# One block from routing to collection, first queries loaded early, value gathers moved, and expert biases as a one-hot product

## The chip, the cores and the metric

The kernel runs on one core of one Trainium2 chip. The metric is device time in microseconds (us) for one execution; lower is better. The engines run side by side and meet at semaphores: TensorE (PE, matrix products and transposes into PSUM), VectorE (DVE), ScalarE (ACT), GpSimd (POOL), and SyncE (SP), which here issues most transfers. Sixteen DMA engines carry them between device memory and on-chip SBUF.

## What is computed

Four layers work on x of 32 sequences x 32 positions x 512 (1024 tokens). Layer 1, which the change touches, is grouped-query attention over a paged cache followed by a mixture of eight experts, one expert for each token:

```python
q = rope(rmsnorm(x @ Wq.T)); k = rope(rmsnorm(x @ Wk.T)); v = x @ Wv.T      # 32 query heads, 8 key heads, D = 128
kc, vc = k_cache[block_table], v_cache[block_table]                         # 16 pages of 32 per sequence
probs  = softmax(where(valid, q @ concat(kc, k).T * SCALE, -1e30))
c      = (probs @ concat(vc, v)) @ Wo.T
gates  = softmax(c @ gate_w.T + gate_b); selected = argmax(gates, -1)
out    = sum over j of where(selected == j, c @ expert_w[j].T + expert_b[j], 0)
x      = x + out
```

Layer 0 (a convolution and a gated network) comes before it, layers 2 and 3 (low-rank products and a ternary gated network) after it.

## The kernel before

The program is a row of blocks. In a block each engine runs its own list; a block ends when all engines have, and the next begins then. The order inside a list is the order in which the code is written. A `run_steps` or `unit_steps` loop peels its first rounds and runs the others in a hardware loop.

**Projection** (`project_phase`). Token tiles of 128 times weight groups of 512 columns. Ten groups are queries and keys: they are normalised and rotated with the tables `rope_c` and `rope_s` (both in the buffer `rope`), transposed, and stored by SP in `qk_scr` in device memory. The last two groups are values: for 16 tiles ACT copies the sums into `q_vs` (two buffers) and SP stores them in `v_scr` (L944). SP then waits for all stores (`stored`, `v_stored`), which ends the block. Meanwhile `cache.load_keys` and `cache.load_values` bring the cached pages of sequence 0.

**Attention** (`attention_phase`). A unit is one key head of one sequence: 32 x 8 = 256 units. Products in three passes want each operand as a high and a low part. For a unit ACT makes the high part of the keys (`high_keys`, L1326) and of the queries (`high_queries`, L1335), DVE the low parts (`low_keys`, L1389; `low_queries`, L1395); PE scores (`a_sc`); DVE masks and takes the maximum (L1407); ACT exponentiates; POOL normalises (`a_pn`, L1292); PE transposes and mixes with the values (`a_oo`). SP's `load(b, s)` issues the new key page and the queries of a sequence (L1246, L1248), the 16 cached key pages (L1156) and the new values (L1255). The cached values come by gathers from POOL (L1167), four for a sequence: for sequence 1 ahead of the units, for later ones behind units 4 to 7 of the sequence before.

**Output projection** fills `xt` (tokens by features), which is the experts' input.

**Routing and experts** (`expert_phase`). PE transposes eight tiles of `xt` through two PSUM buffers `px`, copied out by ACT (even tiles) and DVE (odd tiles), and multiplies each by the gate weights (L1694, L1700). From the logits DVE works out, in a chain of small steps, the selection `sel`, each token's slot and each slot tile's expert; tokens are sorted by expert into 15 tiles of 128 slots. POOL scatters the token rows to `x_slots` (L1866). SP loads the weights of slot tiles 0 and 1 (L1657) as soon as the tiles are known, then rows 0, and, once PE has folded the layer-2 weights (`p_fold`, L1718 to L1724, whose operand shares a buffer with rows 1), rows 1, and the biases of all experts in every partition (L1683, into `xt`). For each slot tile ACT and DVE/POOL split weights and rows, PE makes 12 products (`e_py`), DVE adds the expert's bias (`add_bias`, L1826) and POOL stores the rows in `y_slots` (L1878).

**Collection** (`collect_phase`), a block of its own: POOL gathers each token's row from `y_slots` (L1904), PE transposes (L1916), DVE adds to the residual (L1924), ACT and DVE/POOL split the result for the next layer.

## Time and profile before

| | us |
|---|---|
| median of 3 runs | 1754.73 (1754.27 to 1755.84) |
| profiled execution, device time | 1757.58 |
| profiled execution, span in the trace | 1755.5 |
| PE busy | 1618.2 |
| DVE, ACT, POOL busy | 1149.6, 867.9, 669.5 |

Times in the trace count from the span's start. Busy time is that of instructions that work on data; what an engine waited for is inferred from semaphores. The granted clock (PEclk) is the share of TensorE's full 2.4 GHz: 0.50 is 1.2 GHz. PE's instructions overlap, so starts tell more than durations.

### The profile page before, as it was taken

To read this page: it belongs to the slowest core of one execution; us is meant where nothing else is said; L and a number is where in the kernel's file an instruction comes from. 1 tells how busy PE (TensorE), PEld (TensorE's weight loads), DVE (VectorE), ACT (ScalarE), POOL (GpSimd) and SP (SyncE) were. 2 spreads that over 40 slices of the span, in tenths; PEclk is the share of its full clock that TensorE was granted. 3 is DMA by queue.
4 is the path that set the end of the run, shared out by engine and by line. 5 is a ranking of instruction groups with operands and counts; after the bars stand their busy time and mean duration, and the time that the engine had idled before them with its cause. 6 is when DMAs were issued, how large, how long until landed. Compare 5 with 4: busy or idle time off the path is not lost. (4 is left out here: it accounts for less than half of the span.)

```text
span 1755.5 us, 34386 instructions
## 1 busy us (share of the span) xinstructions
PE 1618.2 (92%) x9904; PEld 1418.4 (81%) x9904; DVE 1149.6 (65%) x2924; ACT 867.9 (49%) x2027; POOL 669.5 (38%) x677
## 2 busy tenths in 40 slices
PE   4899897999999799999999999999899986779988
PEld 3788685888887699999999999998788874557767
DVE  6344547999993488888888888876644525652763
ACT  2211114554553599999999999987111114421110
POOL 0122125655653255555555555553322215540000
PEclk9899998999999899999999999999899978979999
DMA  4511255334433588788888888876554449720112
GB/s 157 198 48 48 83 169 192 116 119 126 131 109 134 184 262 299 265 278 298 284 269 283 292 290 266 285 258 191 175 144 136 126 157 331 291 73 25 60 48 90
DMA packets 222561, 319.97 MB, mean 182 GB/s; under 512 B 19906, under 2 KB 164962, under 8 KB 220452
## 3 DMA queue, kind: packets, MB, share of 16 engines
q1 hardware_dynamic: 201588, 243.97, 42.7%
q0 software_dynamic: 20912, 75.25, 12.7%
q8 instruction: 32, 0.52, 0.1%
q14 instruction: 29, 0.24, 0.0%
HBM read 265.06 MB, written 54.02 MB: 182 GB/s over the span
## 5 line engine op out<-in xcount | busy, mean ns | idle before, releaser
L1292 POOL TENSOR_SCALAR a_pn<-a_pr,a_rc 128x544 f32<-128x544 f32 x256 | 196.9, 769 | 277.5 <-DVE a_rc L1416 272.3
L1474 PE MATMUL a_oo<-a_ptm,a_vb 128*128 128x128 f32 x2048 | 271.5, 275 | 4.0 <-DMA a_vb<-in_v_rows,a_vidx 2.0
L1474 PEld LDWEIGHTS a_oo<-a_ptm,a_vb 128*128 128x128 f32 x2048 | 253.4, 191 | 7.8 <-issue 5.5
L1407 DVE CUSTOM_DVE_ANT_0 a_sm<-a_sc,a_mask 128x544 f32<-128x544 f32 x256 | 185.5, 724 | 53.1 <-PE a_sc L122 48.0
L1343 ACT ACTIVATE a_pr<-a_sm,a_mx 128x544 f32<-128x544 f32 x256 | 192.3, 751 | 53.6 <-DVE a_mx L1407 51.2
L1389 DVE TENSOR_TENSOR a_kl<-a_kb,a_kh 128x544 fp32r<-128x544 f32 x256 | 186.1, 727 | 0.5 <-ACT a_kh L1326 0.5
L120 PE MATMUL a_sc<-a_kh,xh 128*128 128x256 f32 (+1 forms) x512 | 169.6, 331 | 10.6 <-DVE a_kl L1389 10.6
L1326 ACT ACTIVATE a_kh<-a_kb 128x544 fp32r<-128x544 f32 x256 | 166.7, 652 | 0.0
L120 PE MATMUL q_acc<-q_wh,xh 128*128 128x512 f32 x384 | 159.4, 415 | 5.0 <-DVE q_wl L1046 4.2
L1460 PE MATMUL a_tpm<-ident_sb,a_pn 128*128 128x128 f32 x1024 | 154.2, 273 | 1.9 <-DVE a_ptn L1372 1.5
L122 PE MATMUL q_acc<-q_wh,xl 128*128 128x512 f32 x384 | 152.3, 397 | 0.0
L121 PE MATMUL q_acc<-q_wl,xh 128*128 128x512 f32 x384 | 152.1, 396 | 0.0
L1310 ACT ACTIVATE a_ptm<-a_tpm 128x512 f32<-128x512 f32 x256 | 150.5, 588 | 1.4 <-PE a_tpn L1461 1.3
L121 PE MATMUL a_sc<-a_kl,xh 128*128 128x256 f32 (+1 forms) x512 | 148.3, 290 | 0.0
L122 PE MATMUL a_sc<-a_kh,xh 128*128 128x256 f32 (+1 forms) x512 | 148.1, 289 | 0.0
L1167 POOL DMA_INDIRECT a_vb<-in_v_rows,a_vidx x128 | 133.1, 1040 | 25.9 <-issue 24.1
L971 POOL TENSOR_TENSOR q_qr<-q_qc,q_qs 128x512 f32<-128x512 f32 x80 | 103.5, 1294 | 102.5 <-PE q_tp L1118 76.7
L1460 PEld LDWEIGHTS a_tpm<-ident_sb,a_pn 128*128 128x128 f32 x1024 | 120.8, 142 | 2.4 <-issue 1.7
L120 PE MATMUL wo_acc<-slots_hi,wo_mh 128*128 128x512 f32 x256 | 102.7, 401 | 8.1 <-POOL slots_lo L533 8.1
L120 PEld LDWEIGHTS a_sc<-a_kh,xh 128*128 128x128 f32 x512 | 98.0, 191 | 14.6 <-DVE a_kl L1389 11.4
L533 POOL TENSOR_TENSOR slots_lo<-slots_raw,slots_hi 128x512 fp32r<-128x512 f32 x32 | 50.5, 1577 | 136.8 <-ACT slots_hi L529 136.8
L121 PE MATMUL wo_acc<-slots_lo,wo_mh 128*128 128x512 f32 x256 | 102.2, 399 | 0.0
(312 smaller groups left out, 3797.5 us busy)
## 6 DMA issues: line engine op xcount, KB each, us to landing
a_kb<-in_kT_pages SPq DMA_DIRECT2D x512, 128.0 KB, 4.6
qk_scr<-q_st SPq DMA_DIRECT2D x80, 256.0 KB, 2.3
gu_raw<-in_w_gu SPq DMA_DIRECT2D x33, 512.0 KB, 3.9
a_qk<-qk_scr SPq DMA_DIRECT2D x32, 512.0 KB, 6.1
o_scr<-a_ob SPq DMA_DIRECT2D x31, 512.0 KB, 4.5
rope<-in_w_e SPq DMA_DIRECT2D x30, 512.0 KB, 6.1
q_raw<-in_w_qkv SPq DMA_DIRECT2D x11, 1024.0 KB, 5.3
slots_raw<-in_w_o SPq DMA_DIRECT2D x32, 256.0 KB, 2.7
```

What stands on the lines that cost most here:

```text
L120: nc.tensor.matmul(out, w_hi, x_hi, start=start, stop=False)
L121: nc.tensor.matmul(out, w_hi, x_lo, start=False, stop=False)
L122: return nc.tensor.matmul(out, w_lo, x_hi, start=False, stop=stop)
L1167: self.nc.gpsimd.indirect_dma_start(self.values[s][:, j, :], None, self.d["v_rows"], bass.IndirectOffsetOnAxis(ap=self.rows[s][:, j:j + 1] ...
L1292: nc.gpsimd.tensor_scalar(pn[v][:], pr[v][:], rc[:, v:v + 1], 1.0, ALU.mult, ALU.mult).then_inc(normed, 1)
L1310: nc.scalar.activation(ptm[q][:], tpm[q % 2][:], ACT.Copy).then_inc(moved_m, 1)
L1326: nc.scalar.activation(pages(kh[v], 0, PAGES_ALL), kb[slot][:, :, h, :], ACT.Copy).then_inc(high, 1)
L1343: nc.scalar.activation(pr[v][:], sm[v][:], ACT.Exp, bias=mx[:, v:v + 1], scale=-1.0, accum_out=den[:, v:v + 1]).then_inc(exped, 1)
L1389: nc.vector.tensor_tensor(pages(kl[v], 0, PAGES_ALL), kb[slot][:, :, h, :], f32(pages(kh[v], 0, PAGES_ALL)), ALU.subtract).then_inc(low, 1)
L1407: nc.vector.tensor_tensor_reduce(out=sm[v][:], in0=sc[v][:, SCORES], in1=mask[s][:], scale=-ATT_SCALE, scalar=3e38, op0=ALU.add, op1=ALU.m ...
L1460: nc.tensor.transpose(tpm[v][:, j, :], pn[v][:, j * P:(j + 1) * P], g["ident"][:])
L1474: nc.tensor.matmul(oo[:, v, :], vb[s][:, j, h * D:(h + 1) * D], ptm[u % 4][:, j, :], start=j == 0, stop=False)
```

## The change

*Attention's start.* The query and new-key loads of a sequence become `cache.load_new`; for sequence 0 SP calls it in projection after half of the value tiles, once all query stores are seen. The waits for the value stores move from the end of projection to just ahead of attention's first load of new values. Projection's value tiles are staged in `rope`, so `a_qk0` can exist then. ACT and DVE prepare key and query parts head by head. The value gathers of sequence 1 move behind units 4 to 7.

*Routing.* The gate is computed with its weights as the stationary operand, in two halves of 512 tokens, copied to SBUF by ACT and turned back by PE.

*Biases.* The one-hot selection is transposed; the biases (8 rows of 512, in a high and a low part) are multiplied by it and added to the residual by DVE, in 8 groups, ahead of the second half of the fold. `add_bias` becomes a copy (`take_results`) into two rows of `xt`. SP loads the weights of slot tile 1 after rows 1.

*One block.* Collection's steps stand at the end of the expert block's lists. POOL waits for the last stores itself. The loads `lr_fa` and `lr_wb` share one buffer, and pairs of PSUM tiles are made one, to fit.

```diff
 # projection
-        vs = [c.sb(f"q_vs{n}", [P, W]) for n in range(2)]
+        vs = [g["rope"][:].rearrange("p c a t d -> p (c a t d)")[:, n * W:(n + 1) * W] for n in range(2)]
@@ SP
                 for n in range(NV):
                     grp, tile = divmod(n, TT)
+                    if n == NV // 2:
+                        for u in range(2):
+                            sp.wait_ge(stored[u], 16 * (NQ // 2))
+                        cache.load_new(sp, 0, 0)
                     sp.wait_ge(v_staged, n + 1)
...
-                for u in range(2):
-                    sp.wait_ge(stored[u], 16 * (NQ // 2))
-                    sp.wait_ge(v_stored[u], 16 * (NV // 2))
@@ ACT
                     act.wait_ge(done, NQ + n + 1)
+                    if n == 0:
+                        act.wait_ge(rotated, NQ)
 # CacheLoads
+    def load_new(self, sp, b, s):
+        projected = self.g["qk_scr"][at(b)].rearrange("o p g r -> (o p) (g r)")
+        queries = HK * REP * S
+        sp.dma_start(self.queries[s][:], projected[:, 0:queries]).then_inc(self.qk_in[s], 16)
+        sp.dma_start(self.keys[s][:, NPP].rearrange("p h k -> p (h k)"), projected[:, queries:]).then_inc(self.qk_in[s], 16)
 # attention, SP load
                     if not early(b, 1):
+                        cache.load_new(sp, b, s)
                         cache.load_keys(sp, b, s)
...
                         sp.wait_ge(v_padded, 2)
+                        for n in range(2):
+                            sp.wait_ge(cache.v_stored[n], 16 * (HK // REP * TT // 2))
@@ POOL
-                    if V_FROM <= h < V_FROM + VCH and not early(n, HK) and exists(n, HK):
+                    if V_FROM <= h < V_FROM + VCH and exists(n, HK):
                         cache.load_values(1 - s, h - V_FROM)
...
-                cache.take_rows(pool, 1, 1)
-                for j in range(VCH):
-                    cache.load_values(1, j)
@@ ACT
-                for n in range(Q_AHEAD):
-                    high_queries(n, 0, n, 0)
+                high_queries(0, 0, 0, 0)
                 for n in range(HIGH_AHEAD):
                     high_keys(n, n, 0)
+                    high_queries(n + 1, 0, n + 1, 0)
 # routing and experts, SP
+                sp.dma_start(bias_raw, d["L1_ffn_expert_b"]).then_inc(e_bias_in, 16)
...
+                weights_of(0)
                 sp.wait_ge(scattered, 16 * TT)
                 rows(0, 0)
                 sp.wait_ge(folding, 1)
                 rows(1, 1)
-                sp.dma_start(bias, d["L1_ffn_expert_b"].rearrange("(o e) f -> o (e f)", o=1).to_broadcast([P, EXPERTS * H])).then_inc(e_bias_in, 16)
+                weights_of(1)
@@ PE
+                def gate(half):
+                    pe.wait_ge(x_even, TT // 4 * (half + 1))
+                    pe.wait_ge(x_odd, TT // 4 * (half + 1))
+                    cols = slice(half * HALF, (half + 1) * HALF)
                     for k in range(KT):
+                        last = nc.tensor.matmul(pz_t[:, half, :], gw[:, k, :], x_t[:, k, cols], start=k == 0, stop=k == KT - 1)
+                    last.then_inc(products, 1)
...
+                pe.wait_ge(bias_split, 1)
+                pe.wait_ge(sel_moved, 2)
+                for n in range(2 * KT):
+                    k, half = n // 2, n % 2
+                    if n >= 2:
+                        pe.wait_ge(bias_added, n - 1)
+                    out = px[n % 2][:].rearrange("p k s -> p (k s)")
+                    chosen_by = sel_t[:, half * HALF:(half + 1) * HALF]
+                    nc.tensor.matmul(out, bias_hi[:, k * P:(k + 1) * P], chosen_by, start=True, stop=False)
+                    nc.tensor.matmul(out, bias_lo[:, k * P:(k + 1) * P], chosen_by, start=False, stop=True).then_inc(bias_made, 1)
                 pe.wait_ge(weighted, 1)
@@ DVE
+                dve.wait_ge(bias_hi_made, 1)
+                nc.vector.tensor_tensor(bias_lo, bias_raw, f32(bias_hi), ALU.subtract).then_inc(bias_split, 1)
                 dve.wait_ge(mixing, 1)
...
+                for n in range(2 * KT):
+                    cols = slice(n % 2 * HALF, (n % 2 + 1) * HALF)
+                    dve.wait_ge(bias_made, n + 1)
+                    nc.vector.tensor_tensor(resid[:, n // 2, cols], px[n % 2][:].rearrange("p k s -> p (k s)"),
+                                            resid[:, n // 2, cols], ALU.add).then_inc(bias_added, 1)
...
-                    nc.vector.tensor_tensor(y[u], py[u][:], bias[:, bass.ds(expert * H, H)], ALU.add).then_inc(e_y_done, 1)
+                    nc.vector.tensor_copy(y[u], py[u]).then_inc(e_y_done, 1)
@@ POOL
                 for t in (SLOT_TILES - 2, SLOT_TILES - 1):
                     store(t, t % 2)
+                for u in range(2):
+                    pool.wait_ge(e_stored[u], 16 * ((SLOT_TILES + 1 - u) // 2))
                 for t in range(TT):
+                    nc.gpsimd.indirect_dma_start(y_rows[:, t, :], None, y_slots, bass.IndirectOffsetOnAxis(ap=slot_of[:, t:t + 1], axis=0)).then_inc(c_y_in[t], 16)
```

SP, from the last query stores of projection to the first loads of attention, before (`a_qk` queries, `a_kb` keys, `a_vn` new values; branches are the change of block):

```order
L938 DMA qk_scr<-q_st 128x4x128 x7
L944 DMA v_scr<-q_vs 128x512 x16
L915 UNCONDITIONAL_BRANCH
L1241 UNCONDITIONAL_BRANCH
L1246 DMA a_kb<-qk_scr 128x256
L1248 DMA a_qk<-qk_scr 128x1024
L1255 DMA a_vn<-v_scr 32x1024
```

and the same place of the changed kernel:

```order
L938 DMA qk_scr<-q_st 128x4x128 x7
L948 DMA v_scr<-rope 128x512 x8
L1158 DMA a_qk<-qk_scr 128x1024
L1159 DMA a_kb<-qk_scr 128x256
L948 DMA v_scr<-rope 128x512 x8
L915 UNCONDITIONAL_BRANCH
```

The two loads for sequence 0 stand ahead of the last eight value stores.

DVE at attention's start, before (`a_ptn` padded buffers, `xh<-a_qk` low query parts, `a_kl` low key parts, `a_sm` the first use of scores):

```order
L1426 MEMSET a_ptn3 128x128
L1375 COPY a_length0<-lens 128x1
L1383 TENSOR_SCALAR a_mask0<-keyidx_sb,a_length0 128x544
L1395 TENSOR_TENSOR xh<-a_qk0,xh 128x128 x3
L1389 TENSOR_TENSOR a_kl0<-a_kb0,a_kh0 128x544
L1389 TENSOR_TENSOR a_kl1<-a_kb0,a_kh1 128x544
L1407 ISA a_sm0,a_mx<-a_sc0,a_mask0 128x544
```

and after:

```order
L1385 COPY a_length0<-lens 128x1
L1405 TENSOR_TENSOR xh<-a_qk0,xh 128x128
L1399 TENSOR_TENSOR a_kl0<-a_kb0,a_kh0 128x544
L1393 TENSOR_SCALAR a_mask0<-keyidx_sb,a_length0 128x544
L1405 TENSOR_TENSOR xh<-a_qk0,xh 128x128
L1399 TENSOR_TENSOR a_kl1<-a_kb0,a_kh1 128x544
L1405 TENSOR_TENSOR xh<-a_qk0,xh 128x128
L1445 MEMSET a_ptn0 128x128
```

The first key part no longer stands behind mask, memsets and three query parts.

PE in routing, before, from the last transposes of tokens to the fold (`r_px` transposed tokens, `r_pz` logits, `r_rank` counts, `r_fold` the fold):

```order
L1694 MATMUL r_px<-ident_sb,x_tokens 128x128 x4
L1700 MATMUL r_pz<-r_gw,rope 128x8 x12
L1712 MATMUL r_rank<-r_sel,r_before 128x64
L1713 MATMUL r_rank<-r_sel,r_ones 128x64
L1718 MATMUL r_fold<-slots_raw,lr_fa 128x128 x8
L1722 MATMUL r_fold<-lr_wb,slots_raw 128x512 x4
L1724 MATMUL r_fold<-lr_wb,lr_mixed 128x512 x2
```

and the whole of routing after, up to the first two of the eight bias groups (`r_two` holds the turned logits and the turned selection; `e_wh`, `e_wl` hold biases and selection):

```order
L1727 MATMUL r_px<-ident_sb,x_tokens 128x128 x24
L1735 MATMUL r_two<-rope,r_gw 8x512 x4
L1727 MATMUL r_px<-ident_sb,x_tokens 128x128 x8
L1735 MATMUL r_two<-rope,r_gw 8x512 x4
L1741 MATMUL r_pz<-ident_sb,gu_raw 128x8 x8
L1754 MATMUL r_rank<-r_sel,r_before 128x64
L1755 MATMUL r_rank<-r_sel,r_ones 128x64
L1759 MATMUL r_two<-ident_sb,r_sel 8x128 x8
L1764 MATMUL r_fold<-slots_raw,lr_in 128x128 x8
L1774 MATMUL r_px<-e_wl,e_wh 128x512
L1775 MATMUL r_px<-e_wl,e_wh 128x512
```

The selection's transposes and sixteen bias products now stand ahead of the fold's last six products.

## Rows read from the trace of the kernel before

**Rows 1.** The page, busy us by engine, share of the span, instructions.
```profile
PE 1618.2 (92%) x9904; PEld 1418.4 (81%) x9904; DVE 1149.6 (65%) x2924; ACT 867.9 (49%) x2027; POOL 669.5 (38%) x677
```

**Rows 2.** SP's timeline at the hand-over: start, us in all, what [idle before].
```profile
558.29 25.53 SPq L944 DMA_DIRECT2D v_scr<-q_vs  x10
...
586.00 0.34 SPq L1246 DMA_DIRECT2D a_kb<-qk_scr  x1
586.39 0.43 SPq L1248 DMA_DIRECT2D a_qk<-qk_scr  x1
...
590.38 9.53 SPq L1156 DMA_DIRECT2D a_kb<-in_kT_pages  x16
```

**Rows 3.** Timelines of ACT, PE, DVE and POOL at attention's start.
```profile
590.44 0.91 ACT L1335 ACTIVATE xh<-a_qk 128x128 fp32r<-128x128 f32 x4 [6.97 <-DMA a_qk<-qk_scr]
...
607.45 0.65 ACT L1326 ACTIVATE a_kh<-a_kb 128x544 fp32r<-128x544 f32 x1
...
624.54 0.65 ACT L1326 ACTIVATE a_kh<-a_kb 128x544 fp32r<-128x544 f32 x1
...
592.71 0.58 PE L120 MATMUL a_sc<-a_kh,xh 128*128 128x256 f32 x1 [9.88 <-DVE a_kl L1389]
...
595.11 0.72 DVE L1407 CUSTOM_DVE_ANT_0 a_sm<-a_sc,a_mask 128x544 f32<-128x544 f32 x1 [1.82 <-PE a_sc L122]
...
592.82 1.28 POOL L1167 DMA_INDIRECT a_vb<-in_v_rows,a_vidx  x1 [0.30 <-issue]
```

**Rows 4.** Transfers issued from 584 to 606 us: size, median us to landing.
```profile
a_kb<-in_kT_pages SPq DMA_DIRECT2D x16, 128.0 KB, 6.2
```

**Rows 5.** Busy time by stretch, the attention loop.
```profile
core 0: us, PE busy (x) PEld busy (x) DVE busy (x) ACT busy (x) POOL busy (x), PEclk, DMA share, GB/s
622.00:1205.00 583.00, 580.03 (x5003) 574.18 (x5002) 475.93 (x1489) 532.70 (x1430) 312.68 (x388) 1.00 0.85 279
```

**Rows 6.** The same view: routing, the fold, the expert loop.
```profile
1417.00:1422.30 5.30, 2.24 (x19) 2.03 (x20) 1.15 (x6) 1.53 (x3) 0.53 (x1) 1.00 0.45 146
1422.30:1438.30 16.00, 16.00 (x79) 15.98 (x78) 2.08 (x3) 1.31 (x3) 0.00 (x0) 0.50 0.95 352
...
1446.00:1453.50 7.50, 6.91 (x12) 2.84 (x12) 0.42 (x2) 0.00 (x0) 5.67 (x7) 0.76 0.90 276
...
1480.00:1525.00 45.00, 35.28 (x160) 26.49 (x160) 30.70 (x40) 25.24 (x31) 26.91 (x29) 1.00 0.98 351
```

**Rows 7.** PE's timeline: routing, fold, first expert product; set-up of the convolution.
```profile
1417.76 1.06 PE L1694 MATMUL r_px<-ident_sb,x_tokens 128*128 128x128 f32 x8 [1.37 <-PEq L711]
...
1451.60 1.88 PE L1724 MATMUL r_fold<-lr_wb,lr_mixed 128*128 128x512 f32 x4
...
1464.87 0.79 PE L120 MATMUL e_py<-e_wh,slots_hi 128*128 128x512 f32 x1 [0.56 <-DVE slots_lo L1834]
...
1469.73 0.56 PE L122 MATMUL e_py<-e_wh,slots_lo 128*128 128x512 f32 x1
...
27.27 1.89 PE L448 MATMUL s_pk<-s_drow,ident_sb 1*16 1x512 f32 x2
```

**Rows 8.** Timelines of DVE, SP, ACT and POOL, routing to collection.
```profile
1438.42 0.23 DVE L129 TENSOR_TENSOR r_z<-r_pz,r_gb 128x64 f32<-128x64 f32 x1 [4.23 <-PE r_pz L1700]
...
1542.65 0.69 DVE L1924 TENSOR_TENSOR resid<-y_px,resid 128x512 f32<-128x512 f32 x1 [9.11 <-PE y_px L1916]
...
1459.62 0.81 SPq L1660 DMA_DIRECT2D slots_raw<-x_slots  x2
1460.48 0.43 SPq L1683 DMA_DIRECT2D x_tokens<-in_L_ffn_expert_b  x1
...
1471.81 1.06 ACT L1854 ACTIVATE e_wh<-rope 128x1024 fp32r<-128x1024 f32 x1 [5.34 <-DMA rope<-in_w_e]
...
1533.84 0.54 POOL L1878 DMA_DIRECT2D y_slots<-lr_fa  x1 [2.93 <-DVE lr_fa L1826]
1538.05 1.04 POOL L1904 DMA_INDIRECT y_rows<-y_slots,slot_of  x1 [3.68 <-SPq L1900]
```

More of the change, by code:

```diff
@@ L1182, in attention_phase @@
         kb, vb, k_in, v_in = cache.keys, cache.values, cache.k_in, cache.v_in
-        qk = [c.sb(f"a_qk{n}", [P, HK * G]) for n in range(2)]
+        qk, qk_in = cache.queries, cache.qk_in
         vn = [c.sb(f"a_vn{n}", [P, HK * D]) for n in range(2)]
@@ L1283, in step @@
                     v, h, s = u % 2, u % HK, u // HK
-                    if h == 1 and not early(n, HK) and exists(n, HK):
+                    if h == 1 and exists(n, HK):
                         cache.take_rows(pool, i * 2 + (1 + s), 1 - s)
```

183 lines of the change are left out of this document (96 added, 87 removed).

## The prediction

> **What bounds the kernel now.** I began with the page. TensorE (PE) is busy for 92% of the span [rows 1], so a change is worth what it takes off the times in which PE waits or works slowly, and only those. The busy time by stretch then sorts the stages that the change touches. From 622 to 1205 us PE is busy for 580.0 of 583 us [rows 5]: inside the attention loop nothing is to be had, and whatever an edit gains before it moves the whole loop forward. Where projection hands over to attention, PE sits idle for 9.88 us before the first score at 592.71 [rows 3]. In routing PE is busy all 16 us from 1422.3 to 1438.3, but at 0.50 of its clock (1.2 GHz instead of 2.4), with narrow products [rows 6]. In the expert loop (1480 to 1525) PE is busy for 35.3 of 45 us while the DMA engines are at 0.98 and 351 GB/s: there bytes are the bound [rows 6]. Between the last expert tile and collection only a transfer and a change of blocks run [rows 8].
>
> **Part 1, start of attention.** Three things stand in those 9.9 us. (a) SP issues its last value store by 583.82 (558.29 + 25.53), waits for it to land, and attention's first instruction is at 586.00: 2.18 us [rows 2]. After the change this wait stands in front of the new values' load inside attention, so the block can end some 0.3 to 0.5 us after the issue; I take a start at 584.2, 1.8 us earlier. (b) ScalarE (ACT) waits until 590.44 for the queries of sequence 0, issued at 586.39 [rows 2, 3]. After the change both loads are issued when eight of the sixteen value tiles are stored, thus around 569, with 15 us for a landing that takes 4: the wait of 4.44 us goes. SP waits there for all query stores first, long issued, and has two issues of 0.4 us ahead of the store of a tile that comes every 2.8 us [rows 2]: nothing. (c) ACT made four query parts (0.91 us) before the first key part. Now one stands there, and VectorE (DVE) splits the same head at once instead of three queries: of the 2.27 us from ACT's start at 590.44 to the first score at 592.71 [rows 3] about 0.45 goes. Sum: the first score 1.8 + 4.4 + 0.45 = 6.7 us earlier. DVE's mask and four small memsets, about 1.1 us, now come behind the first two key parts, and end about when the first scores are complete; before, those scores reached DVE at 595.11 [rows 3], after at some 588.3. I take **6.6 us**, between 3 and 7.2. What is late next is the rival "keys" below.
> The value gathers for sequence 1 were four GpSimd (POOL) issues of 1.0 to 1.3 us up to 594.1 [rows 3], ahead of its first normalisation at 597.2. With the earlier start they would be in its way; they now stand behind units 4 to 7, where a unit takes 2.44 us (607.45 to 624.54 are seven) and POOL has one normalisation and one gather of 1.28 us to do [rows 3], just as in every later turn of the loop. Their data is needed at unit 8's mix, twelve steps in. Zero. The value tiles of projection are staged in the old cosine table instead; ACT's new wait for the last rotation is met already, since the last query tiles were transposed before. Zero.
>
> **Part 2, routing.** Before, 8 tiles are transposed and 32 gate products (64 records) made with 8 moving columns each, until DVE gets the logits at 1438.42 [rows 6 to 8]. After, the gate is 8 products with 8 stationary and 512 moving columns, full fp32, and 8 tiny transposes turn the result back. The nearest row for such a product is the fold, also fp32 with 512 columns: 4 records in 1.88 us at full clock, so starts 0.43 us apart but for the last one's tail [rows 7], two records for each product, so 0.86 us, 1.71 at half clock. One half of the gate is 4 of these: 3.4 us, or 6.8. The six transposes ahead are paced by the copies out of two buffers (like DVE's 128x512 of 0.69 us [rows 8], about 1.4 us per pair): from 1417.76 [rows 7] the first gate can start at 1421.8. At full clock: 3.4, two transposes 1.0, copy of the last tile 0.8, 3.4, ACT's copy 0.8 and the turn back 0.8 make 1432.1, a gain of 6.3. At half clock throughout: 6.8 + 1.7 + 0.9 + 6.8 + 0.9 + 0.9 make 1440.0, a loss of 1.6. Which? Before, the clock stood at 1.00 until 1422, after a stretch in which PE did transposes and waited, and then stayed at 0.50 for 16 us of dense transposes and 8-column products [rows 6]; in the fold, dense with 512 columns, it came back (0.76 on average over 7.5 us) [rows 6]. The new gate does what the fold does, apart from the stationary side. So I expect the clock to fall at about the start of the first gate half and to return within it or the next: 1.2 to 3.4 us above the fast case. I take **3.8 us**, between -1.6 and 6.3.
>
> **Part 3, from the logits to the weights.** Call the logits' time L (1438.4 before). DVE's chain to the slots and tiles is unchanged, 7.2 us. PE has 8 transposes of the selection more (the 8 of [rows 7] took 1.06 us; up to 1.8 at half clock). Then, new: bias into the residual, 8 groups of 2 products with 512 columns. The expert products at half clock start 0.44 us apart (1464.87 to 1469.73, eleven steps) [rows 7]; only 8 rows are filled, which I price as a full product: a product of the convolution's set-up with 1 row and 16 columns filled took 0.94 us for 512 fp32 columns [rows 7], as long as a full one in the fold at half clock. So 0.88 us a group, close to DVE's addition of 0.69 us [rows 8] plus hand-over with two buffers: 7.0 us, from L+8.1 to L+15.1. Full clock gives 5.9, as DVE is then the pace. PE is in order, so the second fold (12 records, 0.43 us each at full clock, twice that at half) moves behind: it ended at L+15.1 before (1453.5) [rows 7], now at L+20.2 to L+25. I take L+21.5. The Trainium skill (TensorE: Matmul & The Clock Gate, Why this matters for your kernels) says that a product with a quarter of the rows filled takes the time of a full one; that row agrees. Were it priced by the rows it fills, bias would run at DVE's pace and the fold end 1.1 us earlier. The fold's end gates the load of rows 1, now also of weights 1, and ACT's first weight part. Before, what came last was the scatter (rows 0 were asked for at 1459.62, once it had landed) [rows 8] and the first product began at 1464.87, L+26.5. After: fold L+21.5, then ACT's copy, two weight parts of 1.0 [rows 8] and x, 3.2 us in all, and DVE's last part, 1.6 us: L+26.3. So the 7 us of bias and fold are hidden behind the scatter for about 5, and the first product neither gains nor loses.
> The gain is in bytes. Before, 2 MB of bias went to all partitions (a broadcast of 16 KB) [rows 8], ahead of the third tile's weights, for which ACT sat idle 5.34 us until 1471.81 [rows 8]. That load is gone; 16 KB stand early in its place. At 351 GB/s [rows 6] 2.1 MB are 6.0 us. Weights 1 (1 MB, 3.0 us) now start after the fold, so that DMA engines have little to do between the scatter's end and the fold (L+19 to L+21.5): of the 6.0 us about 2.3 go back. **3.7 us**, between 0 and 6. Per tile nothing changes: 1.57 MB, 4.5 us, PE needs 3.5; DVE's addition becomes a copy of the same length, and its register load goes, neither on the path.
>
> **Part 4, one block.** The last store is issued by 1534.38, the first gather begins at 1538.05 [rows 8]. A store needs about 2 us to land (the 2.18 of part 1 holds one landing); SP sees that, ends the block, then POOL starts. Now POOL waits for the store itself: **1.0 us**, between 0.4 and 1.6. The collection's own steps are the same.
>
> **Sum.** 6.6 + 3.8 + 3.7 + 1.0 = 15.1 us. Against the profiled execution (span 1755.5, time 1757.58, so 2.1 around it, and 2.85 above the median of 1754.73) that is a span of 1740.4; on the median 1739.6 us.
>
> **Rivals.**
> *The clock stays at half in routing.* For it: 16 us of busy PE did not raise it; the gate fills 8 columns of the array and the bias 8 rows. Against: what streams is as in the fold, which brought the clock back. Part 2 is then -1.6 instead of 3.8, the fold ends at L+25 and part 3 loses 1.5: 1754.7 - 8.2 = 1746.5.
> *Keys of sequence 1 take the place of the queries.* ACT needs them for unit 8, at 607.45 before [rows 3], at 600.8 after. SP issues them from 590.38 for 9.5 us, 6.2 us to landing [rows 2, 4], so they are there at 604.3. After, SP must first see the value stores land (585.6) and POOL's memsets (586.0), then issue three loads: keys from 588.3. With the 2 MB of gathers out of the way they should go at the loop's 8.1 us and land by 600.5. If they don't, up to 3.7 us come back: 1743.3.
> *Bias on the path.* If bias and fold run to L+25 with the gate fast, part 3 gives 0.5: 1742.8.
> *Slower: the clock stays low into the expert loop.* With the second weights held back until after the fold, the first two products could come apart too far for the clock to rise. A tile is then 12 x 0.44 + 0.9 = 6.2 us of PE against 4.5 of DMA: 14 tiles give 24 us and the result is 1763. It decides at the first product: before, 5 us of dense products at half clock were enough (0.44 us apart until 1469.73, full speed for the next), and that product stays dense, so this is unlikely.
> *The queries aren't early.* If SP's load stood behind the last value stores, (b) would be gone: SP's order shows it ahead of eight of them. No chance worth a number.
>
> **Numbers.** Forecast (1736.5 to 1742.5) 0.52; clock at half in routing 0.20; keys 0.09; bias on the path 0.07; better than forecast, down to 1734, 0.05; slower by the clock or by a wait that I don't see 0.04; gains cancelled to within 0.2% 0.03. The range 1735 to 1747 leaves out the ends of the clock rival, the very good cases and the last two: under 0.2. A measurement of this kernel tells 0.2% (3.5 us) from no change; all cases but the last two are over it: faster 0.93, same 0.03, slower 0.04.
>
> **What will show it.** Part 1: first score at 585.9 to 586.2, ACT without a wait for a_qk, and at unit 8 either no idle time before the key part or a wait on in_kT_pages. Part 2: DVE's first addition of logits 14.5 to 15 us after PE's first transpose where it was 20.7, and the granted clock in the gate. Part 3: fold's end against DVE's logits (21.5 us), first expert product (26.3 us), ACT's idle time before the third tile's weights near zero. Part 4: first gather under 3 us after the last store's issue. The prediction is wrong if the attention loop runs at another pace than 2.44 us per unit, or if a tile of the expert loop takes longer than 4.6 us.

## The result, and the profile after

| | before | after |
|---|---|---|
| median, us | 1755.28 (1754.27 to 1756.8, 4 runs) | 1743.68 (1742.34 to 1744.83, 4 runs) |
| ratio, with 95% interval | | 0.9933 (0.9917 to 0.9948) |
| profiled execution: time, span | 1757.58, 1755.5 | 1744.83, 1743.1 |

11.6 us were gained where 15.1 were forecast (12.4 in the spans of the two profiles). PE's total hardly moved against [rows 1], so what went is idle time:

```profile
PE 1619.0 (93%) x9888; PEld 1409.4 (81%) x9888; DVE 1153.2 (66%) x2932; ACT 870.5 (50%) x2032; POOL 668.1 (38%) x677
```

PE's timeline after (start, us in all, engine, line, operation, count, idle time before and what ended it). It answers to [rows 3, 7]; `r_two` now holds the turned gate, and later the experts' sums:

```profile
583.05 0.40 PE L122 MATMUL q_acc<-q_wh,xl 128*128 128x512 f32 x1
586.54 0.39 PE L120 MATMUL a_sc<-a_kh,xh 128*128 128x256 f32 x1 [3.09 <-DVE a_kl L1399]
...
1409.11 1.07 PE L1727 MATMUL r_px<-ident_sb,x_tokens 128*128 128x128 f32 x8 [1.37 <-PEq L711]
...
1413.06 3.60 PE L1735 MATMUL r_two<-rope,r_gw 128*8 128x512 f32 x8
...
1418.56 3.59 PE L1735 MATMUL r_two<-rope,r_gw 128*8 128x512 f32 x8 [0.87 <-DVE rope L1835]
...
1430.45 3.54 PE L1764 MATMUL r_fold<-slots_raw,lr_in 128*128 128x128 f32 x16 [4.02 <-DMA lr_in<-in_w_wb]
1433.92 0.49 PE L1774 MATMUL r_px<-e_wl,e_wh 8*128 8x512 f32 x1
...
1438.19 0.62 PE L1774 MATMUL r_px<-e_wl,e_wh 8*128 8x512 f32 x1
1438.62 0.62 PE L1775 MATMUL r_px<-e_wl,e_wh 8*128 8x512 f32 x1
...
1441.17 6.70 PE L1778 MATMUL r_fold<-lr_in,slots_raw 128*128 128x512 f32 x8
1447.71 1.88 PE L1780 MATMUL r_fold<-lr_in,lr_mixed 128*128 128x512 f32 x4
...
1454.22 0.79 PE L120 MATMUL r_two<-e_wh,slots_hi 128*128 128x512 f32 x1 [1.19 <-DVE slots_lo L1903]
...
1545.54 0.77 PE L120 MATMUL l_acc<-xh,lr_hi_w_b 128*128 128x512 f32 x1 [5.64 <-PEq L1673]
```

The first score stands 3.49 us behind projection's last product. The gate's halves run at full clock (3.60 and 3.59 us). But the fold now waits 4.02 us for the layer-2 weights, sixteen bias products follow, and the first expert product begins at 1454.22.

Busy time by stretch after (columns as in [rows 5]): attention loop, routing, the logits to the end of the fold's first half, the two parts of the bias, the two parts of the fold's second half, expert loop.

```profile
620.00:1205.00 585.00, 582.59 (x5038) 576.64 (x5037) 479.13 (x1499) 536.16 (x1440) 312.25 (x389) 1.00 0.83 278
1409.00:1423.30 14.30, 12.54 (x56) 5.32 (x56) 3.25 (x10) 3.96 (x7) 0.53 (x1) 1.00 0.84 285
1423.30:1434.00 10.70, 5.08 (x29) 4.54 (x29) 5.76 (x26) 1.06 (x2) 3.75 (x4) 0.68 0.80 272
1434.00:1437.20 3.20, 2.47 (x9) 1.19 (x9) 2.77 (x6) 0.00 (x0) 2.29 (x4) 0.97 0.93 316
1437.20:1441.20 4.00, 4.00 (x9) 2.13 (x9) 2.59 (x4) 0.00 (x0) 1.86 (x2) 0.50 0.96 391
1441.20:1446.00 4.80, 4.80 (x7) 2.15 (x7) 0.69 (x1) 0.00 (x0) 0.00 (x0) 0.50 0.21 57
1446.00:1449.60 3.60, 3.60 (x9) 1.41 (x8) 0.00 (x0) 0.00 (x0) 0.00 (x0) 0.83 0.00 0
1469.00:1514.00 45.00, 35.28 (x162) 26.64 (x161) 31.70 (x40) 27.10 (x31) 28.79 (x31) 1.00 0.96 351
```

In routing the clock is 1.00 where [rows 6] had 0.50. It falls for the first time behind the logits, while the fold waits (0.68 on average from 1423.3 to 1434.0), so the fold's first half takes 3.54 us. It is back for the first bias groups (0.97) and falls again in the middle of the bias. The attention loop and the expert loop run as before.

The other engines' timelines after, in this order DVE, ACT, SP and POOL, for [rows 2, 3, 8]:

```profile
1423.28 0.23 DVE L129 TENSOR_TENSOR r_z<-r_pz,r_gb 128x64 f32<-128x64 f32 x1 [4.86 <-PE r_pz L1741]
...
584.87 0.31 ACT L1345 ACTIVATE xh<-a_qk 128x128 fp32r<-128x128 f32 x1 [0.79 <-PEq L915]
...
601.16 0.66 ACT L1336 ACTIVATE a_kh<-a_kb 128x544 fp32r<-128x544 f32 x1
...
1455.94 1.06 ACT L1939 ACTIVATE e_wh<-rope 128x1024 fp32r<-128x1024 f32 x1 [3.34 <-DMA rope<-in_w_e]
...
1459.19 1.06 ACT L1939 ACTIVATE e_wh<-rope 128x1024 fp32r<-128x1024 f32 x1 [0.46 <-DMA rope<-in_w_e]
...
1411.28 0.42 SPq L1683 DMA_DIRECT2D x_slots<-slots_raw  x1
1411.74 3.76 SPq L1579 DMA_DIRECT2D slots_raw<-in_w_a  x1
...
1441.96 8.00 SPq L1691 DMA_DIRECT2D slots_raw<-x_slots  x2
...
1521.82 0.54 POOL L1968 DMA_DIRECT2D y_slots<-x_tokens  x1 [2.71 <-DVE x_tokens L1895]
1524.33 1.03 POOL L1977 DMA_INDIRECT rope<-y_slots,slot_of  x1 [1.97 <-DMA y_slots<-x_tokens]
...
1541.37 1.26 POOL L1661 TENSOR_TENSOR xl<-resid,xh 128x512 fp32r<-128x512 f32 x1 [0.95 <-ACT xh L1948]
```

ACT no longer waits for queries, nor for keys at unit 8 (601.16, before 607.45). Of the two loads of rows in SP's row at 1441.96, the second left only behind the fold.

The stretch up to projection's last product (L122, `q_acc`), which no edit touches, took between 581.2 and 585.2 us in the 14 traces. So I compare stretches, from starts in each trace. L is DVE's first addition of logits.

| us | before | before, 2nd trace | after |
|---|---|---|---|
| last product of projection to first score | 10.28 | 9.92 | 3.49 |
| last product of projection to first transpose of routing | 835.33 | 832.87 | 826.06 |
| first transpose of routing to L | 20.66 | 21.72 | 14.17 |
| L to end of the fold | 15.1 | 15.3 | 26.3 |
| L to rows 0 asked for | 21.2 | 21.3 | 18.7 |
| L to first expert product | 26.5 | 26.6 | 30.9 |
| L to last store | 95.4 | 95.4 | 98.5 |
| last store to first gather | 4.21 | 4.21 | 2.51 |
| collection's last low part to first low-rank product | 1.01 | 1.01 | 2.91 |

### The profile page after: what moved, and what is told of

It is laid out like the page before. It is cut to its first block and busy times, and to the rows that moved or that the text cites. A ratio compares the mean times of both kernels' runs of the same rounds, so it can differ in the third digit from the quotient of the medians.

```text
span 1743.1 us, 34306 instructions
## 1 busy us (share of the span) xinstructions
PE 1619.0 (93%) x9888; PEld 1409.4 (81%) x9888; DVE 1153.2 (66%) x2932; ACT 870.5 (50%) x2032; POOL 668.1 (38%) x677
## 5 line engine op out<-in xcount | busy, mean ns | idle before, releaser
L122 PE MATMUL q_acc<-q_wh,xl 128*128 128x512 f32 x384 | 153.6, 400 | 0.0
L122 PE MATMUL a_sc<-a_kh,xh 128*128 128x256 f32 (+1 forms) x512 | 148.2, 290 | 0.0
```

What stands on the lines that cost most here:

```text
L122: return nc.tensor.matmul(out, w_lo, x_hi, start=False, stop=stop)
```

## The experiments

My theory after these readings: the start of attention and the faster gate gave 13 to 14 us, and 3 of them went back between logits and the last store, because the fold meets a transfer that the slower gate had hidden, and because fold and bias stand ahead of the first expert product. The rival: bytes bind the whole stage from routing to the last tile, so that nothing in that chain matters. Each kernel is compared with runs of the kernel before on its chip.

One trace says only so much about this stage. Two kernels below, with the queries late and with the collection apart, have the changed kernel's code from the logits to the last store. From starts in each trace:

| us | after | queries late | collection apart |
|---|---|---|---|
| L to end of the fold | 26.3 | 27.1 | 25.3 |
| L to first expert product | 30.9 | 31.7 | 29.9 |
| L to last store | 98.5 | 99.0 | 95.5 |

So the same code differs by up to 1.8 us at the first product and 3.5 at the last store; the three traces with the old stage (before twice, and the start alone) have 95.4 to 95.8. The changed stage thus lost 3.1 us in its own trace, and 0.1 and 3.6 in the two others. Below, a smaller difference between two single traces decides nothing.

**The start of attention alone.** The kernel before with the parts of the diff from projection to attention.

> The kernel before with the change to attention's start alone (query and new-key loads of sequence 0 in projection, waits for the value stores moved, order of key and query parts, value gathers of sequence 1 behind units 4 to 7). In the two profiles the first score came 6.2 us earlier (592.71 to 586.54), yet the first transpose of routing came 8.64 us earlier (1417.71 to 1409.07): 0.5 us of the rest is a shorter wait for a gather near 1169, and 1.6 us that PE's clock was at half for some 3 us behind that wait before and not after. Theory A: the start is worth its 6.2 us and the rest is chance of where the clock fell; the kernel takes 1748.5 to 1749.5, and its first transpose of routing stands 6 to 6.8 us ahead of the one before, unless the clock again holds behind the gather. Theory B: the earlier start also keeps the clock up behind the gather, every time; then 1746.5 to 1747.5 and 8 us or more at routing's first transpose.

1750.65 us against 1755.7; ratio 0.9972 (0.9960 to 0.9984). The first score again comes 3.48 us behind the last product, and routing 828.91, so 6.4 and 4.0 us earlier than in the two traces of before. That is 2.85 more than in the changed kernel, and two rows, of PE's timeline and of busy time by stretch, show where: PE waits 1.90 us early in the output projection (0.58 in the changed kernel), and then runs the stretch behind it at a clock of 0.62, not 1.00.

```profile
1236.60 0.50 PE L120 MATMUL wo_acc<-slots_hi,wo_mh 128*128 128x512 f32 x1 [1.90 <-POOL slots_lo L533]
```

```profile
1236.60:1241.00 4.40, 4.40 (x12) 3.46 (x13) 3.15 (x3) 0.00 (x0) 2.17 (x1) 0.62 0.49 119
```

Theory A in the rows: the first score gains its 6.4 to 6.8 us, and such waits add or take 1 to 3 us from trace to trace. The time lies 1.15 us above theory A's range; the ratio makes it a gain of 4.9 us, between 2.8 and 7.0, so it does not size the step more finely.

**Before, a second trace.**

> The kernel before once more, for a second trace of it. In its first trace PE's clock stood at half for some 3 us behind a 2.0 us wait for a value gather near 1169, which cost 1.6 us; in five traces of kernels with the earlier start it did not, after waits of 1.4 to 1.8 us. Theory A: that fall comes with the longer wait of this kernel, and is seen again. Theory B: chance; then it is as likely not there, and the time from projection's last product to the first transpose of routing is 833 to 834 us instead of 835.3. The time up to projection's last product, which the change does not touch, may differ by up to 2 us from the 582.4 of the first trace, as it has among the kernels run so far (581.2 to 585.2).

1756.41 us, one run. Busy time by stretch behind the last wait for value gathers, in the kernel before's first trace (the wait is 1.98 us, up to 1169.12) and in its second, with the wait's row of PE's timeline between them:

```profile
1169.00:1173.00 4.00, 3.88 (x20) 3.82 (x21) 0.70 (x4) 1.07 (x3) 0.64 (x1) 0.59 0.78 261
```

```profile
1167.85 1.16 PE L1474 MATMUL a_oo<-a_ptm,a_vb 128*128 128x128 f32 x8 [1.23 <-DMA a_vb<-in_v_rows,a_vidx]
```

```profile
1167.80:1173.00 5.20, 5.15 (x44) 5.13 (x45) 3.34 (x12) 3.74 (x11) 2.08 (x3) 1.00 0.68 223
```

The wait was shorter and the clock did not fall, so theory A is out; theory B had it, with 832.87 us where it said 833 to 834. Over all 14 traces the last gather wait was 1.15 to 1.84 us in twelve, and the clock stayed at 1.00 behind it in each; it was 1.98 and 2.12 us in two, of two different kernels, and the clock fell in both. How long the wait comes out varies from trace to trace without an edit (1.98 and 1.23 here), so 2.5 us of the difference between the first two profiles up to routing (9.3 us) are chance. Against the second trace it is 6.8, of which the start has 6.4.

**Queries late again.**

```diff
 # changed kernel, projection, SP
-                    if n == NV // 2:
-                        for u in range(2):
-                            sp.wait_ge(stored[u], 16 * (NQ // 2))
-                        cache.load_new(sp, 0, 0)
...
+                for u in range(2):
+                    sp.wait_ge(stored[u], 16 * (NQ // 2))
 # attention, SP load
-                    if not early(b, 1):
-                        cache.load_new(sp, b, s)
+                    cache.load_new(sp, b, s)
```

> The changed kernel with one step taken back: the loads of sequence 0's queries and new key page are issued at attention's start again (projection's end waits for the query stores alone, which are long in), all else as changed. The changed kernel has its first score 3.49 us behind projection's last product, the kernel before 10.28 and 9.92 in two traces. Theory A (my sum: block end 1.8, query wait 4.4, order 0.45): only the 4.4 come back, so the first score stands 7.6 to 8.2 us behind the last product, ACT waiting 4 to 4.7 us for a_kb or a_qk, and the kernel takes 1747.5 to 1748.7. Theory B (the early start had other limits, the keys of sequence 1 or the new values, that soon take its place): the first score moves by the 4.4, but by unit 8 less than 3 us are left, and the time is below 1747.

1749.21 us, above the ranges of both theories; ratio 0.9959 (0.9946 to 0.9973), so 4.6 us of the changed kernel's gain in the ratios (0.0026 x 1757). The first score stands 9.45 us behind the last product: 5.96 came back, more than the 4.4 of theory A, and 5.6 are left at routing. ACT's timeline:

```profile
589.51 0.31 ACT L1343 ACTIVATE xh<-a_qk 128x128 fp32r<-128x128 f32 x1 [6.75 <-DMA a_kb<-qk_scr]
```

The block does begin 1.7 us earlier (583.63, 1.90 behind the last product; before 3.57). But the query load, issued that much sooner, lands 5.9 us after it and not 4.4: little of the early block end is left without the early load. The edits at the start are worth 6.4 to 6.8 together, and the early load most of that.

**The old gate.** PE's part; ACT's two copies of the turned gate go.

```diff
-                for t in range(TT - 2):
-                    turn(t)
+                turn(0)
+                turn(1)
                 pe.wait_ge(w_in, 64)
-                gate(0)
...
+                for t in range(TT):
+                    if t + 2 < TT:
+                        turn(t + 2)
+                    last = gate(t)
+                last.then_inc(logits, 1)
```

> The changed kernel with the gate of the kernel before (tokens as stationary operand, 8 moving columns, 32 products interleaved with the transposes). The logits then come 20.7 us after PE's first transpose instead of 14.2 (6.5 later). Theory A (the faster gate mostly met the load of layer-2 weights): these land at about the same time, 21.3 us after the first transpose, so the fold loses its wait of 4.0 us and only about 2.5 to 3.5 us come through to the end: 1746.2 to 1747.2. Theory B: the whole 6.5 us come through, 1750.2. Theory C: nothing comes through, as bytes bound the expert loop: within 1 us of the changed kernel's 1743.7.

1747.37 us; ratio 0.9960 (0.9946 to 0.9973). L comes 21.74 us behind the first transpose, 7.6 later than in the changed kernel. The first expert product is at L + 26.5 instead of 30.9, so 3.1 us of the 7.6 reach it, and 2.6 the first low-rank product (2.3 to 4.2 at the first product, with the spread above): theory A, though the time is 0.2 us above its range, and by the ratios 4.7 us came back. PE's timeline, and busy time by stretch:

```profile
1410.85 1.11 PE L1727 MATMUL r_px<-ident_sb,x_tokens 128*128 128x128 f32 x4 [2.33 <-DMA r_tile_no<-in_tile_no]
```

```profile
1410.80:1429.20 18.40, 18.30 (x88) 18.21 (x88) 2.09 (x4) 2.30 (x4) 0.00 (x0) 0.50 0.92 339
```

The old order reaches the wait for the set-up loads after two tiles of transposes and stands there for 2.33 us; in the new one six tiles of transposes cover these loads. In the three other traces with the old gate PE met the same wait, 2.30 to 2.32 us, and routing was at half clock around its end and behind it; in all ten with the new one the clock was 1.00 all through. Order and shape were changed together, so which of them holds the clock is not shown.

**Layer-2 weights first.**

```diff
 # changed kernel, routing, SP
+                lr.load(sp, d)
                 sp.wait_ge(zero_set, 1)
...
-                lr.load(sp, d)
```

> The changed kernel with SP's three loads of layer-2 weights issued ahead of the zero fill of x_slots. In the changed kernel the first half of the fold waited 4.0 us for these weights (issued behind 3.9 MB of zeros) and everything of PE's list up to the first expert product stood behind it. Theory A (the wait is on the path): fold begins about 3 us after DVE's logits instead of 7.2, the second half ends at 19 to 21 us after them instead of 26.3, the first expert product comes at 24 to 26 instead of 30.9, bound by rows 0, which are asked for when the scatter has landed (18.7 after the logits, 5.2 us from issue to product before); time 1737.5 to 1739.5. Theory B (bytes bound it): the first product moves, but the weights of the later tiles come no earlier, and the loop's end moves by under 1.5 us: 1742 to 1743.7. Theory C: the zero fill now ends after the slots are known and holds the scatter back, by up to 3 us: 1743 to 1746.

1739.81 us; ratio 0.9911 (0.9896 to 0.9926), 3.9 us better than the changed kernel: the wait was on the path, as theory A says, though less came than it said. The intervals of the two ratios overlap a little, but each of the 4 runs (1739.03 to 1741.15) is below each of the changed kernel's (1742.34 to 1744.83). The fold begins at L + 3.0 and ends at L + 22.8, the first product is at L + 27.4, the last store at L + 94.1 instead of 98.5. The fold's first half ran at half clock here too (1426.0 to 1429.4), with no wait ahead of it, so what makes the clock fall there is not shown. Theory C holds for a part. POOL's first scatter:

```profile
1431.93 1.09 POOL L1956 DMA_INDIRECT x_slots<-x_tokens,slot_of  x1 [22.50 <-DMA x_slots<-slots_raw]
```

It waits for the zeros until L + 8.8 (in the changed kernel the scatter begins at L + 6.1), and rows 0 are asked for at L + 20.6.

**No bias products.** PE's products go, and DVE's eight additions with them; the output lacks the biases.

```diff
-                for n in range(2 * KT):
...
-                    nc.tensor.matmul(out, bias_hi[:, k * P:(k + 1) * P], chosen_by, start=True, stop=False)
-                    nc.tensor.matmul(out, bias_lo[:, k * P:(k + 1) * P], chosen_by, start=False, stop=True).then_inc(bias_made, 1)
```

> The changed kernel without the sixteen bias products and DVE's eight additions of them to the residual: the experts' biases are left out of the output. This prices the bias where it stands. Theory A (it is on the path, as the fold's second half, the weights of tile 1 and the first weight split stand behind it): the second half of the fold ends 7 to 8 us earlier, at 18 to 19.5 us after DVE's logits; then rows 0 (asked for 18.7 after the logits, 5.2 to 6 to the first product) come last, and the first expert product comes at 24 to 25.5 instead of 30.9. The end moves by less than the 5.5 to 6.5 us, since the weights of later tiles set the pace: 1738.5 to 1740.5. Theory B (bytes bound the whole stage): under 1 us at the end, 1743 or more. My prediction had the bias hidden, which would give no change in the first product.

1739.73 us; ratio 0.9907 (0.9891 to 0.9924). The fold ends at L + 17.4 and the first product is at L + 23.9: 8.9 and 7.0 us earlier, and the last store 7.8. The bias was on the path of the first product with all its length (6.0 to 7.8 us with the spread above), as theory A says. In the ratios 4.6 us of it arrive, with intervals that overlap a little; each of the 4 runs (1737.97 to 1740.64) is below each of the changed kernel's.

**Bias behind the fold**, with the weights first. PE's loop over the bias groups moves behind the fold's last product, DVE's behind `fold_lo`, and in ACT's `high_parts`:

```diff
                         if not early(t, 2):
                             act.wait_ge(e_done, t * 2 + (h - 3))
+                        elif not early(t, 1):
+                            act.wait_ge(bias_made, 2 * KT)
```

> The changed kernel with the layer-2 weights loaded ahead of the zero fill (as in the experiment before) and the bias products and additions moved behind the second half of the fold; ACT waits for the last bias product before it writes the high part of tile 1's weights. With the weights first alone the fold's second half ended 22.8 us after the logits, rows 0 were asked for at 20.6, since the zeros landed later and held the scatter, and the first product came at 27.4. Theory A: the fold now ends at 14 to 16, bias at 21 to 22.5, so rows 0 come last and the first product stands at 25.5 to 26.3; the weights of tile 1 go out 7 us earlier; 1737 to 1739. Theory B: the bias merely changes places with the fold on PE; the first product is at 27.4 as before the move and the time 1739.8.

1738.98 us; ratio 0.9901 (0.9884 to 0.9917). Fold at L + 15.7, first product at L + 26.6, last store at L + 93.1. Against the weights first alone, the first product (27.4) and the last store (94.1) moved by less than the spread, and the time is not told apart either: neither theory is shown.

**Weights of tile 1 early as well.**

```diff
                 weights_of(0)
+                weights_of(1)
                 sp.wait_ge(scattered, 16 * TT)
...
-                weights_of(1)
```

> As the kernel with weights first and the bias behind the fold, and SP asks for the weights of tile 1 right behind those of tile 0, ahead of its wait for the scatter, as in the kernel before. DMA engines had little to do between the scatter and rows 0, and ACT's first part of tile 1's weights waited some 3 us for its load. Theory A: this wait goes and the second tile comes up to 3 us sooner, so the end moves by 1 to 3 us against the kernel without this step: 1735 to 1737.5. Theory B: the 1 MB stands in the way of the scatter's own transfers and rows 0 are asked for 1 to 3 us later, which takes back what is won: no change or slower by up to 1 us.

1739.62 us; ratio 0.9908 (0.9891 to 0.9924). Rows 0 are asked for at L + 22.2, 1.5 us later than without it, as theory B says. The loop looks shorter (65.3 us from first product to last store, 66.5 without), but the changed kernel's own code has 65.6 to 67.6 there, so a gain is not shown, and neither is one in the time.

**Zeros early.** SP issues the zero fill behind its last weight load of the output projection; a strip of the layer-3 weight buffer, zeroed by DVE, is its source. The expert block keeps only the waits for `x_zeroed`.

```diff
 # output projection
+        def zero_slots(sp):
+            sp.wait_ge(zero_set, 1)
+            sp.dma_start(x_slots.rearrange("(j p) f -> p j f", p=P),
+                         zero.rearrange("p (o f) -> p o f", o=1).to_broadcast([P, SLOT_TILES, H])).then_inc(x_zeroed, 16)
```

> The changed kernel, with the zero fill of x_slots issued by SP behind its last weight load of the output projection, some 10 us before routing, where DMA engines moved nothing (source: a zeroed strip of another buffer). Layer-2 weights are then the first large load of routing. Theory A (3.9 MB of zeros, and not the 2.3 MB of weights, made the fold wait): the fold begins 3 us after DVE's logits without a wait for DMA, as with the weights first, but the scatter begins at 6.1 after the logits, not at 8.8, and rows 0 are asked for at 18.7; bias ahead of the fold's second half still ends the fold at 22 to 23, so the first product stands at 26.5 to 27.4: 1739 to 1740.5. Theory B: the zeros take the memory's time from the last weight loads of the output projection, and PE waits there: routing's first transpose 1 us or more later than the 826 to 827 us behind projection's last product that the kernels before showed.

1740.42 us; ratio 0.9903 (0.9886 to 0.9921). The fold begins at L + 3.0 without a wait, so it was the 3.9 MB of zeros ahead of them that held the weights. Rows 0 at L + 18.8, but fold end at L + 22.9 and first product at L + 27.6: bias and fold are last, as theory A says. Routing's first transpose stands at 826.22: nothing is lost in the output projection.

**Zeros early, bias behind the fold**, and the same **with the weights of tile 1 early**.

> Zeros early and layer-2 weights early as above, and the bias products behind the fold's second half, as in the kernel of 1739.0. Theory A (there, rows 0 came last, since the zeros held the scatter): scatter at 6.1 after the logits, rows 0 at 18.7, bias done by 21 to 22.5, and the first product at 24 to 24.7 instead of 26.6; the end 1.5 to 2 us earlier, 1737 to 1737.5. Theory B: the tiles' bytes set the end whatever the first product does: 1738.5 to 1739.5.

> The kernel with zeros early and bias behind the fold, with the weights of tile 1 asked for right behind those of tile 0. With the zeros late this had held rows 0 back by 1.5 us and given about as much back in the loop (1739.6 against 1739.0). Theory A: both loads are now in before the scatter's transfers matter, rows 0 at 18.7 to 19.5, and the loop's gain of some 1.2 us stays: 1735.5 to 1737. Theory B: the scatter is held as before, rows 0 at 20 or later, and the time is that of the kernel without this step, within 1 us.

1738.88 us; ratio 0.9894 (0.9878 to 0.9909), and 1738.7; 0.9896 (0.9879 to 0.9914). In the first, rows 0 are asked for at L + 18.5 (L is 1424.97). PE's timeline:

```profile
1427.96 1.95 PE L1769 MATMUL r_fold<-slots_raw,lr_in 128*128 128x128 f32 x16
...
1436.77 1.88 PE L1775 MATMUL r_fold<-lr_in,lr_mixed 128*128 128x512 f32 x4
...
1447.03 1.97 PE L1808 MATMUL r_px<-ident_sb,slots_raw 128*128 128x128 f32 x8 [0.79 <-DVE resid L1893]
1449.56 0.79 PE L120 MATMUL r_two<-e_wh,slots_hi 128*128 128x512 f32 x1 [0.56 <-DVE slots_lo L1908]
```

The first product is at L + 24.6 and the last store at L + 89.6: 6.3 and 9.0 us better than the changed kernel (5.3 and 5.9 against the best of its three traces). The fold's first half takes 1.95 us, at full clock, where the changed kernel had 3.54. Up to the first product this is theory A; its time (1737 to 1737.5) did not come, and 1738.88 is in theory B's range. The trace's stretch before L was 2.7 us longer than in the kernel with late zeros, and the medians (1738.88, 1738.98) don't tell the two apart. Early weights of tile 1 again move rows 0, to L + 20.8, and leave the time as it was: theory B. Both kernels beat the changed one (0.9933, whose interval ends at 0.9917, above both of theirs); which of the last four is best is open.

**Collection in a block of its own**, all else as changed: the loops over `TT` at the ends of the lists stand in a second block.

```diff
+        with nc.Block() as block2:
+            @block2.tensor
+            def _(pe):
                 for t in range(TT):
                     pe.wait_ge(c_y_in[t], 16)
...
```

> The changed kernel with collection's steps in a block of their own again, all else as changed. In the changed kernel the first gather came 2.5 us after the last store (4.2 before), but the change of block to the low-rank products took 2.9 us from the last busy instruction to the next (1.0 before). Theory A: both belong to the one block; apart, the first gather comes 4 us after the last store and the later change of block takes 1 us again, and the two cancel: 1743.2 to 1744.2. Theory B: the 2.9 us have another cause, so only the gather's gain is lost: 1745.0 to 1745.8.

1744.12 us; ratio 0.9936 (0.9922 to 0.9949): no difference, theory A, though it had the first gather 4 us behind the last store. Timelines of POOL and PE:

```profile
1517.85 0.54 POOL L1947 DMA_DIRECT2D y_slots<-x_tokens  x1 [2.70 <-DVE x_tokens L1887]
1523.19 1.04 POOL L1987 DMA_INDIRECT rope<-y_slots,slot_of  x1 [4.80 <-SPq L1956]
...
1542.50 0.76 PE L120 MATMUL l_acc<-xh,lr_hi_w_b 128*128 128x512 f32 x1 [3.74 <-PEq L1956]
```

Apart, the first gather is 5.34 us behind the last store instead of 2.51, and the first low-rank product 1.01 us behind collection's end instead of 2.91. 2.83 lost, 1.90 won: by these rows one block is worth 0.9 us, less than the medians tell apart.

## Why the prediction came out as it did

The time (1743.7) lies inside the range and outside the likeliest case (1736.5 to 1742.5). One term was well sized (part 1), one too small (part 2), and two had the wrong sign (parts 3 and 4).

*Part 1, forecast 6.6: 6.4 to 6.8 at the first score.* The block began 1.8 us earlier as said, ACT had no wait, and the rival "keys" did not come: no idle time at 601.16. What failed is the split into (a) 1.8 and (b) 4.4. They are not two terms that add: without (b), the earlier block and the new order of parts (c) together leave 0.5 to 0.8 us. The rival "keys" was priced with a slip: by [rows 2, 4] the last key page is issued at about 599.5 and takes 6.2 us, which is 605.7, not 604.3.

*Part 2, forecast 3.8: 6.5 to 7.6 at the logits.* The step that failed is "I expect the clock to fall at about the start of the first gate half". It stayed at 1.00; the fast case, worked out as 6.3, was the right one, and its durations hold: 3.4 us were said for a half of four products, 3.6 measured. (The half-clock case adds up to 1439.8, not 1440.0, and "14.5 to 15 us" from transpose to logits is the fast case, while the 3.8 us taken would have meant 16.9; 14.17 came.) I took the clock's fall of [rows 6] as given by the stage. There it fell behind PE's wait of 2.3 us for the set-up loads (as in the old gate's row above), a wait that the new order does not have. Whether the wait or the old products' shape kept it down stays open, as no run changed one without the other.

*Part 3, forecast 3.7: -3.1, in the other two traces of the same code -0.1 and -3.6.* Three steps failed. First, "DVE's chain is unchanged ... PE has 8 transposes more": I put the fold's first half at L + 3 as before, and never asked when its operands land. They land 21.3 us behind routing's first transpose (1430.45 - 1409.11), under a gate that took 20.7; with the gate at 14.2 the fold waits 4.0 us. Second, "7.0 us, from L+8.1 to L+15.1" was right in length (1433.92 to 1441.17 is 7.25) and began at L + 10.6. Third, the fold's second half ran at half clock for most of its 8.4 us. So the fold ended at L + 26.3, not 21.5, and "the 7 us of bias and fold are hidden behind the scatter for about 5" did not hold: the scatter ended where I said (rows 0 were asked for at L + 18.7), and without the bias the first product comes 7.0 us earlier. It stood at L + 30.9 where I said 26.3. The saving in bytes came in part: ACT waits 0.46 us, not 5.34, for the third tile's weights, and first product to last store takes 67.6 us (65.6 and 67.2 in the other two) instead of 69.0; part of the rest shows as ACT's new wait of 3.34 us for the weights of tile 1, which now leave behind the fold. The rival "bias on the path" had the mechanism, with the fold at L + 25, but priced it at only 3.2 us below my forecast.

The bias products have 8 of 128 rows filled and start 0.43 us apart at half clock (1438.19, 1438.62), as the expert products do in [rows 7] with all rows filled (0.44). The prediction's other row for this, 0.94 us in the convolution's set-up, is one of that product's two records; the product took 1.89 us, and a fold product at half clock 1.71, so the comparison holds. The Trainium skill (TensorE: Matmul & The Clock Gate, Why this matters for your kernels) says that a single product with 32 rows filled takes the time of one with 128. These rows agree, with 8.

*Part 4, forecast 1.0: -0.2 against the kernel before, 0.9 against the changed kernel with its collection apart.* The gather's gain was 1.7, above the range given for it. "The collection's own steps are the same" left out the change of block behind them: 2.9 us instead of 1.0.

*The sum.* By the two profiles: 6.8 for the start, 2.5 up to routing that the change does not own, 6.5 in routing, -3.1 and -0.2 make 12.5, with 12.4 in the spans; against the second trace of before 6.4 + 0.4 + 7.6 - 3.1 - 0.2 = 11.1. The medians' 11.6 lie between. The time came within 3.5 us of the forecast partly by luck: the gate's gain, taken too small, paid for about half of what part 3 missed.

## What to carry over

When a stage is made shorter, list the transfers that run under it and when each lands; the first to be late takes the gain, whoever issued it (here 4 of 7 us, won back by the order of SP's issues). A wait that an in-order engine meets early belongs behind everything that does not need it: ahead of the fold's second half the 16 bias products delayed the first expert product by 7 us. With the zeros early, moving them behind the fold brought it 3.0 us forward, a step that the medians do not yet show. Sum stretches against a point that the change does not touch, since one trace of before held 2.5 us that the next did not, and take more than one trace of a stage: the same code differed by 3.5 us from the logits to the last store.

## What I had not expected of the hardware

- A small difference in a wait can cost more than itself, by the clock. At the last gather wait, 1.15 to 1.84 us left it at 1.00 (twelve traces), 1.98 and 2.12 us were followed by 0.66 and 0.67 over the next 5 us; early in the output projection 0.58 us left it, 1.90 us did not (0.62). By the traces a fall costs 1.5 to 1.7 us on top of the wait (2.46 between the two of before less 0.75 of wait, and 2.85 less 1.32 with the start alone). That the length of the wait decides is not shown.
- In each of the ten traces with the new gate the clock held at 1.00 from the first transpose of routing to the logits, and L stood 14.16 or 14.17 us behind it.
- A change of block took 1.0 us behind the short collection block and 2.9 us behind the long expert block with the same work at its end; and 5.34 us from last store to gather behind the long block, 4.21 behind the shorter one of the kernel before. What in a block's length makes the difference was not tried.
